# A graph aggregation unrolled in a hand-written order, with one split shared between ACT and POOL and part of the row work moved into the attention phase

## The edit

The loop over groups is gone: the aggregation is 64 sweeps (a row tile by 2048 columns, 24 matmuls each), and every engine and the load queue has its calls written out one by one. A group's products now stay in all eight PSUM banks for two, later four row tiles; the last four row tiles go by eight chunks of 512 as before. The number of matmuls, of bytes of adj read in the aggregation and of bank evictions over 512 columns (128 adds before, 144 now, 16 of them copies) stays near to what it was. Feature scales come tile by tile, not for four tiles at once. POOL rounds the blocks of the odd sweeps and ACT those of the even ones; POOL also forms Glo, and no longer issues row loads or nboff. alo is written in place over the block; there are six block buffers and four ahi buffers. All loads go through SyncE in a written order. In the aggregation only the 16 lower tiles and one upper tile have their minimum and exponentials taken (17 of 32 rows); for the other 15 upper tiles the left half of the row is loaded again during attention, one per tile, with its minimum and exponentials there. At the start, the index row is built for 2050 instead of 4096 columns, and rows 0 and 1 are summed in two halves, by ACT and DVE. The attention tiles and their other waits are unrolled too.

```diff
-GRP = 4
+GRP = 2
 GROUPS = TILES // GRP
-CW = 512
+CW = 2048
 CHUNKS = N // CW
 STEPS = GROUPS * CHUNKS
-CT = CW // P
+QW = 512
+NQ = N // QW
+CT = QW // P
...
+GS = (2, 2, 4, 4, 4, 4, 4, 4, 4)
+XR = 4
+XGROUPS = TILES // XR
+SWEEPS = 2 * TILES
+TAIL = SWEEPS - NQ
+RING_A = 4
+RING_G = 8
+RAWS = 6
+EARLY = 15
+EXP_ORDER = (0, 2, 4, 6, 8, 10, 12, 15, 14, 16, 18, 20, 22, 24, 26, 28, 30)
...
+def plan_sweeps():
+    sweeps, r0 = [], 0
+    for gi, n in enumerate(GS[:-1]):
+        for sc in range(2):
+            for b in range(n):
+                sweeps.append((r0 + b, sc, 2 * gi + sc, b == 0, b == n - 1))
+        r0 += n
+    return sweeps
+SWEEP = plan_sweeps()
+SUPERS = 2 * (len(GS) - 1)
+ACC_END = 8 * SUPERS + 2 * NQ
+LAST_USE = {SWEEP[v][0]: v for v in range(TAIL)}
+def hi_on_pool(w):
+    return w % 2 == 1
...
-        raw = [sb(f"raw{i}", [P, GRP, CW], F32) for i in range(4)]
-        regS = cursor[0]
-        ahi = [sb(f"ahi{i}", [P, GRP, CW], F32R) for i in range(2)]
-        alo = [sb(f"alo{i}", [P, GRP, CW], F32R) for i in range(2)]
-        Ghi = [sb(f"Ghi{i}", [P, GRP, D], F32R) for i in range(2)]
-        Glo = [sb(f"Glo{i}", [P, GRP, D], F32R) for i in range(2)]
-        gf = sb("gf", [P, GRP, D], F32)
-        xg = [sb(f"xg{i}", [P, GRP, D], F32) for i in range(2)]
+        regW = cursor[0]
+        raw = [sb(f"raw{i}", [P, CW], F32) for i in range(RAWS)]
+        alo = [sb(f"alo{i}", [P, CW], F32R, regW + 4 * CW * i) for i in range(RAWS)]
+        ahi = [sb(f"ahi{i}", [P, CW], F32R) for i in range(RING_A)]
+        Ghi = sb("Ghi", [P, RING_G, D], F32R)
+        Glo = sb("Glo", [P, RING_G, D], F32R)
+        assert cursor[0] <= endK
...
-            load_x(0, 0)
-            for t in range(4):
-                sp.dma_start(row[t][:, :], adj[rows_of(tile_at(0, 0, t)), :]).then_inc(row_first[t], 16)
-            for s in range(4):
-                sp.dma_start(raw[s][:, :, :], adjT[rows_of(s), :].rearrange("p (t i) -> p t i", t=GRP))\
-                  .then_inc(raw_loaded[s], 16)
...
-                for c in range(CHUNKS):
-                    s = CHUNKS * g + c
-                    if not isinstance(g, int) or s + 4 < STEPS:
-                        wait_alone(sp, split_lo, s * 2 + 2)
-                        sp.dma_start(raw[c % 4][:, :, :],
-                                     adjT[bass.ds(s * P + 4 * P, P), :].rearrange("p (t i) -> p t i", t=GRP))\
-                          .then_inc(raw_loaded[c % 4], 16)
-                    if isinstance(g, int) and g == GROUPS - 1 and c == 0:
-                        sp.wait_ge(exp_done, TILES)
...
+            def load_row(r):
+                t = tile_of(r)
+                if r < 2:
+                    for h in range(2):
+                        sp.dma_start(row_of(r)[:, HALF * h:HALF * h + HALF], adj[rows_of(t), HALF * h:HALF * h + HALF])\
+                          .then_inc(row_half[2 * r + h], 16)
+                    return
+                if r % 2 == 0 and r >= 4:
+                    sp.wait_ge(exp_done, EXP_ORDER.index(r - 4) + 1)
+                if r % 2:
+                    sp.wait_ge(rowsum_done, r - 1)
+                    if r == 3:
+                        sp.wait_ge(rowsum_upper, 2)
+                    if r - 2 == EARLY:
+                        sp.wait_ge(exp_done, EXP_ORDER.index(EARLY) + 1)
+                sp.dma_start(row_of(r)[:, :], adj[rows_of(t), :])\
+                  .then_inc(row_loaded[2 if r % 2 else r // 2 % 2], 16)
+            def load_raw(w):
+                if w >= RAWS:
+                    sp.wait_ge(sweep_done, w - RAWS + 1)
...
+            load_x(0); load_row(0)
+            load_raw(0); load_row(1); load_raw(1); load_raw(2); load_row(2); load_raw(3); load_row(3); load_x(1)
+            load_raw(4)
+            load_raw(5); load_raw(6); load_row(4); load_raw(7); load_row(5); load_raw(8); load_raw(9)
+            load_row(6)
...
+            def load_off(p):
+                if p >= 3:
+                    sp.wait_ge(offexp_done, p - 2)
+                sp.dma_start(offr[(p - 1) % 2][:, :], adj[upper_rows(p), 0:HALF]).then_inc(off_loaded[(p - 1) % 2], 16)
...
-            def scales(u, q):
-                gs, par = u * 2 + q, q % 2
-                n = gs * LINKS + 1
-                pool.wait_ge(rowsum_done, gs * GRP + GRP)
-                pool.wait_ge(bn_done, gs * GRP + GRP)
-                pool.wait_ge(const_done, 5)
-                pool.tensor_tensor(quad(pw[:, 0, :]), of_group(deg, u, q), quad(epsdeg[:, :]), ALU.add)
...
-            def greatest_off(r, tile):
-                wait_alone(pool, mn_done, r + 1)
-                pool.tensor_tensor(nboff[:, bass.ds(tile, 1)], mn[:, bass.ds(tile, 1)], off1[:, :], ALU.mult)\
-                    .then_inc(nb_done, 1)
...
+            def scaled(r):
+                pool.wait_ge(g_hi, r + 1)
+                pool.tensor_tensor(Glo[:, r % RING_G, :], gf[r % 2][:, :], Ghi[:, r % RING_G, :].bitcast(F32),
+                                   ALU.subtract).then_inc(g_lo, 1)
+            def split(w):
+                pool.wait_ge(raw_loaded[w % RAWS], raw_count(w))
+                if w >= RING_A:
+                    pool.wait_ge(sweep_done, w - RING_A + 1)
+                pool.tensor_copy(ahi[w % RING_A][:, :], raw[w % RAWS][:, :]).then_inc(hi_pool, 1)
...
+            feature_scales(0); degree(0); scaled(0); degree(1)
+            split(1); scaled(1)
+            split(3); degree(2); scaled(2); degree(3); scaled(3)
+            split(5); feature_scales(1)
+            split(7); degree(4); scaled(4); degree(5)
+            split(9); scaled(5); degree(6)
+            split(11); scaled(6); degree(7)
+            split(13); scaled(7); feature_scales(2); degree(8); scaled(8)
...
-            def split(s, c, h):
-                act.wait_ge(raw_loaded[c % 4], s * 4 - (c % 4) * 4 + 16)
-                act.wait_ge(units, s * 3 + 2 * h + 1)
-                t = slice(2 * h, 2 * h + 2)
-                act.activation(ahi[c % 2][:, t, :], raw[c % 4][:, t, :], ACT.Copy).then_inc(split_hi, 1)
-            def features(gs, par):
-                act.wait_ge(gscale_done, gs + 1)
-                if not isinstance(gs, int) or gs:
-                    act.wait_ge(g_lo, gs)
-                for b in range(GRP):
-                    act.activation(gf[:, b, :], xg[par][:, b, :], ACT.Relu, bias=hs[par][:, 1, b:b + 1],
-                                   scale=hs[par][:, 0, b:b + 1]).then_inc(gf_done, 1)
-                act.wait_ge(gf_done, gs * GRP + GRP)
-                act.activation(Ghi[par][:, :, :], gf[:, :, :], ACT.Copy).then_inc(g_hi, 1)
...
+            def exp_row(r):
+                t = tile_of(r)
+                act.wait_ge(nb_done, EXP_ORDER.index(r) + 1)
+                part = row_of(r)[:, 0:HALF if r % 2 else N]
+                act.activation(part, part, ACT.Exp, bias=nboff[:, col(t)], scale=-OFF, accum_out=zz[:, 1, col(t)])\
+                   .then_inc(exp_done, 1)
+            def split(w, part=slice(0, CW)):
+                act.wait_ge(raw_loaded[w % RAWS], raw_count(w))
+                if w >= RING_A:
+                    act.wait_ge(sweep_done, w - RING_A + 1)
+                act.activation(ahi[w % RING_A][:, part], raw[w % RAWS][:, part], ACT.Copy).then_inc(hi_act, 1)
+            def scaled(r):
+                act.wait_ge(gsc_done, r + 1)
+                if r >= 2:
+                    act.wait_ge(g_lo, r - 1)
+                act.activation(gf[r % 2][:, :], xg[r // XR % 2][:, r % XR, :], ACT.Relu, bias=gs[r % 2][:, 1:2],
+                               scale=gs[r % 2][:, 0:1]).then_inc(gf_done, 1)
+                act.wait_ge(gf_done, r + 1)
+                if r >= RING_G:
+                    act.wait_ge(sweep_done, LAST_USE[r - RING_G] + 1)
+                act.activation(Ghi[:, r % RING_G, :], gf[r % 2][:, :], ACT.Copy).then_inc(g_hi, 1)
...
+            rowsum(0); graph_rows()
+            split(0, FIRST); split(0, SECOND); scaled(0); rowsum(1); scaled(1)
+            split(2); exp_row(0); rowsum(2); scaled(2); rowsum(3)
+            split(4); scaled(3)
+            split(6); exp_row(2); rowsum(4); rowsum(5); scaled(4)
+            split(8); scaled(5); rowsum(6)
...
+            def off_row(p):
+                t = HT + UPPER[p]
+                act.wait_ge(offnb_done, p)
+                part = offr[(p - 1) % 2][:, :]
+                act.activation(part, part, ACT.Exp, bias=nboff[:, col(t)], scale=-OFF, accum_out=zz[:, 1, col(t)])\
+                   .then_inc(offexp_done, 1)
...
+            def split(w, part=slice(0, CW), n=0):
+                if hi_on_pool(w):
+                    dve.wait_ge(hi_pool, hi_rank(w))
+                else:
+                    dve.wait_ge(hi_act, n or hi_rank(w))
+                dve.tensor_tensor(alo[w % RAWS][:, part], raw[w % RAWS][:, part],
+                                  ahi[w % RING_A][:, part].bitcast(F32), ALU.subtract).then_inc(lo_dve, 1)
...
+            def upper_sum(r):
```

(261 more changed lines are left out.)

896 lines of the change are left out of this document (479 added, 417 removed).

## The program it belongs to

```python
h = jnp.maximum(layernorm(x), 0.0)             # x: 4096 x 256
deg = adj.sum(axis=1)                          # adj: 4096 x 4096, f32
dis = (deg + 1e-8) ** (-0.5)
x = x + ((dis[:, None] * adj * dis[None, :]) @ h) @ W.T + b
h = jnp.maximum(layernorm(x), 0.0)
query, key, value = h @ Wq.T + bq, h @ Wk.T + bk, h @ Wv.T + bv
a = jnp.where(mask, query @ key.T * scale, 0.0)          # mask: both rows in the same graph
scores = (a + adj + adj) * jnp.where(mask, 1.0, -1e6)    # outside the mask: -2e6 * adj
x = x + (softmax(scores, axis=-1) * mask) @ value
```

## Where the time went without the edit

| what | value |
|---|---|
| median of 3 executions | 766.15 us (765.96 to 768.44) |
| profiled execution, its own time | 765.85 us |
| span of the profile | 764.1 us |
| busy in the span | PE 680.4, DVE 569.1, ACT 499.9, POOL 135.7 us |
| mean granted TensorE clock | 0.982 of full speed |
| moved by DMA | 170.72 MB, 223 GB/s over the span |

### One profiled run, no edit

How to read it: one execution, slowest core, us unless ns; L and a number is a source line. 1 busy time by engine, 2 the same in 40 slices (tenths; PEclk the granted TensorE clock), 3 DMA queues, 4 the chain that set the end, 5 groups by cost and what they waited for, 6 DMA issues and landing times.

```text
span 764.1 us, 11805 instructions
## 1 busy us (share of the span) xinstructions
PE 680.4 (89%) x3752; PEld 581.6 (76%) x3752; DVE 569.1 (74%) x973; ACT 499.9 (65%) x563; POOL 135.7 (18%) x279
## 2 busy tenths in 40 slices
PE   2058989879899798999999999999999999999997
PEld 1046868768687587777777888998799999998986
DVE  6839889879798897998989757788665555555553
ACT  3898899978899888899985326565543333333332
POOL 6120200202102002020011136644100000000000
PEclk9999999989999989999999999999999999999999
DMA  8997899978898897899957012235214242424220
GB/s 318 420 385 294 317 364 359 349 302 341 317 369 338 350 346 297 328 374 345 353 184 296 6 42 70 98 97 193 97 56 139 69 138 69 138 69 136 72 83 18
DMA packets 37504, 170.72 MB, mean 223 GB/s; under 512 B 3495, under 2 KB 23112, under 8 KB 23112
## 3 DMA queue, kind: packets, MB, share of 16 engines
q1 hardware_dynamic: 33416, 111.33, 38.4%
q0 software_dynamic: 4032, 58.72, 20.4%
HBM read 163.74 MB, written 6.29 MB: 223 GB/s over the span
## 4 chain that ended last, share of the span: by engine, by line
PE 53%; issue 20%; ACT 14%; DVE 6%; POOL 5%; DMA 1%; ACTq 1%; DVEq 1%; POOLq 0%; SPq 0%
PE ps L346 16%; PE ps L348 16%; PE ps L347 16%; ACT row L665 4%; PE ps L1464 4%; ACT ahi L674 3%; ACT row L659 3%; ACT gf L682 2%; DVE aggT L1060 1%; DVE mn L947 1%; POOL xc L612 1%; POOL pw L535 1%; ACT Ghi L685 1%; DVE cmp L898 1%; DMA xc<-in_x_dram 1%
## 5 line engine op out<-in xcount | busy, mean ns | idle before, releaser
L346 PE MATMUL ps<-ahi,Ghi 128*128 128x512 f32 x512 | 206.9, 404 | 59.8 <-DVE aggT L1060 31.8
L347 PE MATMUL ps<-alo,Ghi 128*128 128x512 f32 x512 | 204.8, 400 | 0.0
L348 PE MATMUL ps<-ahi,Glo 128*128 128x512 f32 x512 | 204.6, 400 | 0.0
L970 DVE TENSOR_TENSOR alo<-raw,ahi 128x1024 fp32r<-128x1024 f32 x128 | 153.8, 1225 | 36.4 <-ACT ahi L674 29.7
L346 PEld LDWEIGHTS ps<-ahi,Ghi 128*128 128x128 f32 x512 | 99.6, 194 | 87.3 <-issue 66.7
L674 ACT ACTIVATE ahi<-raw 128x1024 fp32r<-128x1024 f32 x128 | 130.8, 1050 | 47.1 <-PE ps L348 47.0
L659 ACT ACTIVATE row<-row 128x4096 f32<-128x4096 f32 x32 | 115.7, 3614 | 11.9 <-DMA row<-in_adj_dram 10.8
L348 PEld LDWEIGHTS ps<-ahi,Glo 128*128 128x128 f32 x512 | 99.4, 194 | 21.6
L347 PEld LDWEIGHTS ps<-alo,Ghi 128*128 128x128 f32 x512 | 99.6, 195 | 20.6
L853 ACT ACTIVATE PTh<-ps 128x512 fp32r<-128x512 f32 x64 | 38.2, 599 | 96.3 <-PE ps L1464 96.3
L665 ACT ACTIVATE row<-row,nboff 128x4096 f32<-128x4096 f32 (+1 forms) x32 | 91.3, 2854 | 13.3 <-POOL nboff L551 13.3
(11 more groups left out here) (154 smaller groups left out, 1101.1 us busy)
## 6 DMA issues: line engine op xcount, KB each, us to landing
raw<-in_adjT_dram SPq DMA_DIRECT2D x64, 1024.0 KB, 8.8
row<-in_adj_dram POOLq DMA_DIRECT2D x28, 2048.0 KB, 9.4
adjr<-in_adj_dram SPq DMA_DIRECT2D x16, 1024.0 KB, 5.2
row<-in_adj_dram SPq DMA_DIRECT2D x4, 2048.0 KB, 17.2
xg<-in_x_dram SPq DMA_DIRECT2D x16, 256.0 KB, 6.4
xc<-in_x_dram SPq DMA_DIRECT2D x8, 512.0 KB, 3.8
out_dram<-x SPq DMA_DIRECT2D x4, 512.0 KB, 2.8
x_scratch<-x SPq DMA_DIRECT2D x4, 512.0 KB, 5.0
```

Of the source, the lines that this page charges most:

```text
L346: e.matmul(o, lh, rh, start=first, stop=False)
L347: e.matmul(o, lh, rl, start=False, stop=False)
L348: return e.matmul(o, ll, rh, start=False, stop=last)
L970: dve.tensor_tensor(alo[c % 2][:, t, :], raw[c % 4][:, t, :], ahi[c % 2][:, t, :].bitcast(F32), ALU.subtract).then_inc(split_lo, 1)
```

## Forecast, written ahead of the run

No single engine was taken as the aggregation's limit: PE, DVE and ACT wait in turn. 766 less 43 in the aggregation plus 4 given back in attention gives 727 us, range 702 to 752.

## Measured

The kernel now needs 6.2% less time.

The changed kernel takes 718.8 us (716.72 to 719.05) against 766.06 us of the kernel before on the same chips: a ratio of 0.9379, with an interval of 0.9341 to 0.9417.

The account below looks back on a forecast made before the run.

Parts of the forecast that it names:

- The start: Start of the aggregation: first matmul at about 20 us instead of 45, taking 25 us off the path.
- The end of the aggregation: Aggregation: PE from 20 us plus 341 plus some 20 of waits, ending near 381 instead of 424, gaining about 43 us.
- the 341 us of TensorE's work: Steady part of the aggregation: PE's busy time between 40 and 420 us, 341 us, claimed to stay.
- The lighter VectorE: Steady part of the aggregation: DVE keeps alo (153.8 us) and evictions (about 92), but only 17 minima (72) stay.
- The estimate of 340 us for VectorE: Aggregation: DVE's alo, evictions and 17 minima, with small work and the start, come to about 340 us.
- Waits between nearly full resources: Aggregation: some 20 us of waits between three nearly full resources, added to PE's 361 us.
- The price in the attention phase: Attention phase: 15 half-row minima of about 2.2 us in DVE's order hold up PE, some 4 us in all.
- The rival: Aggregation: POOL's copies beside DVE's subtractions could take 5 us; 1 us lost per sweep, about 791 us; slower: chance 0.08.

## Review

### Why the prediction was right, and what it left out

The change made the kernel 49.3 us faster by the profiled spans (764.1 to 714.8). The cause is an aggregation whose matmuls begin 26 us earlier and no longer run in a loop that cost 20 us, most of it at its two turns; some 10 us more come with the new order, banks and buffers together, and 6 us are given back in the attention phase. The predicted 727 us lay 8 us above the measured 718.8, and the range of 702 to 752 held it. That it came so near is in part luck: the gain in the aggregation was put 13 us too low, with its end misread before and after and the loop not priced.

- **The start, predicted at 25 us.** TensorE's first aggregation product moved from 47.1 to 21.0 us, 26.1 us. That this lies on the path was tested: with ScalarE summing four row tiles before the first features again, and VectorE taking its first minimum before the first remainder, TensorE started 24.3 us later and the kernel took 22.5 us more (741.29 against 718.8 us).
- **The end of the aggregation, predicted to move from 424 to 381 us.** This step failed. 424 us was a misreading: there TensorE only left the aggregation for some small weight products and came back to it, and the last eviction began at 452.5 us. After the change it began at 396.3 us. The gain there was 56.2 us, not 43. The 381 us went wrong in one term of its sum: the 341 us of TensorE's work that were to stay are its busy time between 40 and 420 us, with only 1423 of the 1592 matmuls. All of them took 364.4 us, and 21.0 + 364.4 + 10.9 us of waits make 396.3.
- **What the prediction did not price: the loop.** It named only engines waiting in turn for one another. At a turn of the loop over pairs of groups VectorE stood still for 3.28 us (257.71 to 260.99 us), TensorE then waited 3.91 us for an eviction and went on at 0.50 of its granted clock (1.2 GHz), and the group with the turn took 54.7 us instead of 47.9. With that loop written out and the old order of calls kept, the old kernel's aggregation fell from 405.4 to 385.4 us and its time to 0.9755 of what it was; 15.4 us of this are in the two groups with a turn. That is the larger part of the 30.1 us that the aggregation became shorter.
- **The lighter VectorE, which the prediction counted on.** It is not what sped up the old order: with the upper rows' minima and exponentials cut to 8 columns there, the old kernel gained 8 us, and with the loop written out the same cut gained nothing (748.62 against 748.56 us). In the new order VectorE has no room: 36.6 us of minima added to it made the kernel 28.6 us slower. So moving the upper rows' share away (34.2 us of minima) was needed for the new order to reach its time; this is read from adding load, as the upper rows themselves were not put back. The estimate of 340 us for VectorE was too low; it was busy 355 us from 21 us on alone. Its subtractions took 162.2 us where the estimate had 153.8.
- **Waits between nearly full resources, taken as some 20 us.** TensorE was idle 10.9 us in the aggregation, and only 0.02 us between 140 and 340 us.
- **The price in the attention phase, predicted at 4 us.** It was 6.3 us (216.6 against 210.3). With the moved minima and exponentials cut to 8 columns, loads kept, the phase took 211.2 us, so they are 5.4 us of it.
- **The rival, GpSimd's rounding slowed beside VectorE's subtractions to 5 us.** It occurs in part, and VectorE pays too: the median rounding took 1.90 us, the mean 2.19 and the worst 3.99 us, and VectorE's 65 subtractions took some 15 us more than at their median of 2.29 us. That is about 0.25 us per sweep, not the 1 us that would have given 791 us. Rounding on ScalarE alone, without this overlap, was not tried in the new order.

The 26.1 us of the start, the 20.0 of the loop, about 10 of the rest of the aggregation and 6.9 given back in projections and attention add up to 49. The 10 us are a remainder of two single profiles (385.4 less 375.3 us; the aggregation's code of the changed kernel took 375.3 us in one profile and 379.2 in another) and were not split between PSUM banks, buffers and the rounding on GpSimd. With the loop written out TensorE still waited 20.9 us for evictions out of PSUM, in the changed kernel for none, which speaks for the banks. The loop's 20 us were measured in the old order; the new order was not tried in a loop.

### What to carry to other kernels

In a loop body, look at every engine for a wait that is put down to nothing, at the line of the loop, and compare the period of a turn with that of a part without one: here 3.3 us on VectorE became 7 us of the program, because TensorE's granted clock also fell after its pause. Two kernels with equal work can differ by when the first matmul can start, so find which of the inputs it waits for are not its own (here four row tiles, where one was enough). Load taken off an engine pays only where that engine sets the pace: leaving out some 36 us of minima (and the exponentials with them) was worth 8 us or nothing in one order, and adding 36.6 us cost 28.6 us in the other.

### What the runs showed of the hardware that was not expected

**A jump back costs microseconds.** The 3.13 us ahead of VectorE's loop line are listed as "issue", a wait for nothing that the profile shows, and such gaps ahead of a subtraction (6.5 us in two places) are gone when the loop is written out. What the engine does in that time is not in the trace, but one load of instructions by DMA (queue q14, 0.01 MB) falls into each of the two gaps. The Trainium skill, "Runtime: NRT & Kernel Launch", section "Instruction fetch mechanics", says that a taken branch to a target outside the instructions already fetched makes the engine load the target page before it can go on. The place of the gap, its disappearance and the loads in it agree with that; that these loads are VectorE's own is not shown.

**Two engines can block each other on SBUF.** In the changed kernel, GpSimd's rounding and VectorE's subtraction of 2048 columns (POOL, then DVE, by the timeline; the DVE row holds two subtractions):

```profile
171.09 3.99 POOL L694 CAST ahi<-raw 128x2048 fp32r<-128x2048 f32 x1
175.05 2.78 POOL L686 TENSOR_TENSOR Glo<-gf,Ghi 128x256 fp32r<-128x256 f32 x1
```

```profile
171.04 6.19 DVE L1040 TENSOR_TENSOR alo<-raw,ahi 128x2048 fp32r<-128x2048 f32 x2
```

The rounding took 3.99 us beside the first subtraction, where the medians are 1.90 (rounding) and 2.29 us (subtraction), about the sum of both; the second subtraction took some 3.9 us (6.19 less 2.29) beside the end of the rounding and Glo, and Glo 2.78 us where its median is 0.75. The Trainium skill, "SBUF — State Buffer", section "Who interferes with whom", says that a VectorE instruction with two SBUF inputs contends with a GpSimd instruction that reads SBUF. The trace agrees, with these durations. It was not free: the mean subtraction is 0.24 us above its median, some 15 us over 65 of them, and each of the 18 that took more than 2.4 us ran beside a GpSimd instruction. By the 28.6 us that 36.6 us of added VectorE work cost, this is an estimate of 12 us of the kernel's time.
